# One-hots of two of a slab's five units: comparing row numbers with a column instead of an immediate

### Which function is being tuned?

```python
e = jnp.stack([tbl_0[ids[:, 0]], tbl_1[ids[:, 1]], ..., tbl_25[ids[:, 25]]], axis=1)   # [2048, 26, 128]
combined = jnp.concatenate([dense[:, None, :], e], axis=1)                            # [2048, 27, 128]
interactions = jnp.einsum('bfd,bgd->bfg', combined, combined)
iu, ju = jnp.triu_indices(27, k=1)
z = jnp.concatenate([dense, interactions[:, iu, ju]], axis=1)
h = jnp.concatenate([z, dense], axis=1)
h = jnp.maximum(h @ W_top1 + b_top1, 0.0)      # [2048, 512]
h = jnp.maximum(h @ W_top2 + b_top2, 0.0)      # [2048, 256]
y = h @ W_top3                                 # [2048, 1]
```

### What was edited?

DVE compares the row numbers of units 0 and 4 with a column of SBUF that holds k in every partition, where before it compared them with a constant in the instruction. GpSimd writes the columns once at the start, and DVE waits for them before its first one-hot. Units 1, 2 and 3 keep the constant.

```diff
+BY_COLUMN = (0, len(UNITS) - 1)
+        chunk_number = sb("chunk_number", [128, ROW_CHUNKS], f32)
+        chunk_number_made = sem("chunk_number_made")
...
             nc.gpsimd.iota(minus_first_row[:, :], pattern=[[1, 1]], base=0, channel_multiplier=-ROW_CHUNKS,
                            allow_small_or_imprecise_dtypes=True).then_inc(minus_first_row_made, 1)
+            nc.gpsimd.iota(chunk_number[:, :], pattern=[[1, ROW_CHUNKS]], base=0, channel_multiplier=0,
+                           allow_small_or_imprecise_dtypes=True).then_inc(chunk_number_made, 1)
...
                     nc.vector.tensor_scalar(hot[:, k, 0:n, :], hot_rows[:, first:first + n, :],
-                                            float(k), None, ALU.is_equal).then_inc(hot_made, 1)
+                                            chunk_number[:, k:k + 1] if u in BY_COLUMN else float(k), None,
+                                            ALU.is_equal).then_inc(hot_made, 1)
...
+            dve.wait_ge(chunk_number_made, 1)
             make_hot(FIRST, 0)
```

### Where does the old version spend its time?

How to read it: one execution, slowest core, us unless ns; L and a number is a source line. 1 busy time by engine, 2 the same in 40 slices (tenths; PEclk the granted TensorE clock), 3 DMA queues, 4 the chain that set the end, 5 groups by cost and what they waited for, 6 DMA issues and landing times.

```text
span 396.5 us, 8752 instructions
## 1 busy us (share of the span) xinstructions
PE 359.1 (91%) x3088; PEld 353.6 (89%) x3088; DVE 193.1 (49%) x518; ACT 162.3 (41%) x300; POOL 274.6 (69%) x279
## 2 busy tenths in 40 slices
PE   0656697999999999999999999999999999997977
PEld 0655697999999999999999999998999989996966
DVE  1469247674437740774267443774077533733032
ACT  2352366336433634255523643363524542253412
POOL 4777777777777777777777777777777777773000
PEclk9969599999999999999999999999999999998889
DMA  6999332533244322532253324432252125213020
GB/s 190 230 236 280 88 93 62 128 98 98 63 112 114 96 54 78 156 85 61 66 121 102 98 63 112 111 95 57 65 153 53 46 66 125 84 53 71 12 62 1
DMA packets 46978, 39.04 MB, mean 98 GB/s; under 512 B 33463, under 2 KB 39855, under 8 KB 46963
## 3 DMA queue, kind: packets, MB, share of 16 engines
q1 hardware_dynamic: 36220, 18.77, 19.1%
q0 software_dynamic: 8704, 17.84, 17.6%
q10 hardware_dynamic: 2038, 2.23, 2.3%
HBM read 33.06 MB, written 5.76 MB: 98 GB/s over the span
## 4 chain that ended last, share of the span: by engine, by line
POOL 57%; issue 19%; PE 9%; SPq 7%; DMA 6%; ACT 1%; POOLq 0%; DVE 0%; ACTq 0%
POOL rows L391 57%; SPq L288 5%; PE gram L712 4%; DMA hot_ids<-ids 3%; PE lookup L677 2%; DMA pair_products<-stage 1%; DMA inter<-pair_products 1%; DMA rows<-tbl,idx 1%; PE lookup L693 1%; PE lookup L736 0%; SPq L366 0%; PE lookup L737 0%; PE lookup L738 0%; POOLq L165 0%; SPq L314 0%
## 5 line engine op out<-in xcount | busy, mean ns | idle before, releaser
L391 POOL DMA_INDIRECT rows<-tbl,idx x272 | 273.8, 1007 | 86.3 <-issue 81.7
L677 PE MATMUL lookup<-hot,table_high 125*128 125x256 f32 x576 | 149.4, 298 | 17.7 <-DVE table_low L556 13.1
L551 DVE TENSOR_SCALAR hot<-hot_rows 128x512 fp32r<-128x512 f16 (+1 forms) x320 | 109.4, 409 | 102.8 <-PE lookup L677 93.6
L677 PE MATMUL lookup<-hot,table_low 125*128 125x256 f32 x576 | 145.6, 291 | 0.0
L677 PEld LDWEIGHTS lookup<-hot,table_high 125*128 125x128 f32 x576 | 115.0, 200 | 19.5 <-issue 13.1
L677 PEld LDWEIGHTS lookup<-hot,table_low 125*128 125x128 f32 x576 | 115.0, 200 | 0.0
L712 PE MATMUL gram<-emb 128*108 128x104 f32 x1024 | 102.7, 262 | 1.4 <-DVE emb L279 0.9
L712 PEld LDWEIGHTS gram<-emb 128*108 128x108 f32 x1024 | 101.6, 179 | 2.0 <-issue 2.0
L455 ACT COPY stage<-gram 108x416 f32<-108x416 f32 x128 | 64.7, 505 | 38.2 <-PE gram L712 38.2
L276 ACT COPY emb<-lookup 128x512 f32<-128x512 f32 (+1 forms) x40 | 21.8, 544 | 103.4 <-PE lookup L677 103.4
L693 PE MATMUL lookup<-ident,rows 128*128 128x128 f32 x272 | 38.4, 277 | 12.3 <-ACT emb L279 9.6
(11 more groups left out here) (73 smaller groups left out, 276.8 us busy)
## 6 DMA issues: line engine op xcount, KB each, us to landing
pair_products<-stage SPq DMA_DIRECT2D x28, 175.5 KB
rows<-tbl,idx POOLq DMA_INDIRECT x272, 2.6
raw<-tbl SPq DMA_DIRECT2D x5, 448.0 KB
hot_ids<-ids SPq DMA_DIRECT2D x8, 256.0 KB, 3.3
inter<-pair_products SPq DMA_DIRECT2D x16, 117.0 KB
raw<-tbl ACTq DMA_DIRECT2D x4, 448.0 KB
hot_ids<-ids SPq DMA_DIRECT2D x8, 192.0 KB
hot_ids<-ids SPq DMA_DIRECT2D x8, 128.0 KB, 3.4
```

Of the source, the lines that this page charges most:

```text
L391: nc.gpsimd.indirect_dma_start(rows[h][:, n * EMBED:(n + 1) * EMBED], None, tables[f], bass.IndirectOffsetOnAxis(idx[:, tile, f:f + 1], ax ...
L551: nc.vector.tensor_scalar(hot[:, k, 0:n, :], hot_rows[:, first:first + n, :], float(k), None, ALU.is_equal).then_inc(hot_made, 1)
L677: last = nc.tensor.matmul(lookup[fill % LOOKUP_BANKS][:, n * SLAB:(n + 1) * SLAB], part[t][:, k * EMBED:(k + 1) * EMBED], hot[0:ROW_PARTS, ...
```

### How fast was the old version?

| what | before |
|---|---|
| median of 3 runs | 396.16 us (395.32 to 396.7) |
| profiled execution: its own time, its span | 398.29 us, 396.5 us |
| busy share: PE, PE weight loads, POOL, DVE, ACT | 91%, 89%, 69%, 49%, 41% |
| chain that ended last | POOL 57%, issue 19%, PE 9% |
| gathers, L391 | 272, each 940 ns at least, 947 median, 1007 mean |
| one-hots, L551 | 320, 409 ns mean, 109.4 us busy |
| TensorE's waits for gathered rows | 2.5 us, 3 times, all in the last slab |

### What did the forecast say?

The prediction took GpSimd's gathers and TensorE as nearly tied, and summed 396.2 - 2.2 (gathers' gain) + 3.2 (unit 4's delay of TensorE) = 397.2 us; it forecast 397.0 us, 393.8 to 400.2 in 8 of 10 cases.

### Faster or slower?

The kernel now needs 1.2% more time.

The changed kernel takes 400.19 us (median of 4 runs, 399.73 to 403.56) against 396.01 for the kernel before: a ratio of 1.0124, 95% interval 1.0065 to 1.0182. It is slower by 4.2 us. The profiled execution took 399.73 us, its span 397.9 us. The profiled execution of the kernel before took 398.29 us, 2.3 us above the median, so the two spans differ by less than the medians. The difference lies behind the gathers: from the end of the last gather to the end of the span 34.8 us pass before and 32.0 after, with a mean granted TensorE clock of 0.85 and 0.93 there. The end of the gathers is therefore compared, and not only the span.

The account below looks back on a forecast made before the run.

Parts of the forecast that it names:

- GpSimd's gathers and TensorE nearly tie, with the gathers last: Whole kernel: GpSimd issues gathers without a break; TensorE waits for gathered rows only in the last slab, 2.5 us in all.
- the column form drops to one element a cycle and then holds nothing up: One-hot compares of units 0 and 4 on DVE: slower pace, GpSimd no longer held up, gathers 0.95 us instead of 1.09.
- the branch kept for the other case: Compares of units 0 and 4: if the column form keeps the faster pace, nothing moves and the time is 396.2 us.
- The gain of 4 us on the gathers, of which 2.2 could be used: Gathers beside units 0 and 4 end some 0.5 us earlier per slab, near 4 us; TensorE can use about 2.2.
- The price of 3.2 us on TensorE, through splits that follow unit 4: Unit 4 takes 2.8 us instead of 2.22, delaying pair-product splits; some 0.45 us reach TensorE in each of 7 slabs.
- The way to slower: Reading the column adds to each instruction: unit 4 takes 3.4 us, TensorE loses 1.0 us in 7 slabs, 401 us; slower 0.34.

### Why was the prediction wrong?

The change makes the kernel slower by 4.2 us, and the main cause is this: a compare of 512 elements with a column takes 482 ns where one with a constant takes 431, and GpSimd's gathers beside unit 0's longer compares are held up more, 6.1 us in all where it was 3.3. GpSimd issues 272 gathers with no more than 0.32 us between two, and the end of the last one sets the end of the kernel. It moved from 361.69 to 365.95 us, 4.26 us. With unit 0 alone on the column the kernel took 3.0 us more, with unit 4 alone no more.

1. **That GpSimd's gathers and TensorE nearly tie, with the gathers last** was right. With unit 0's compares nearly left out of the kernel before, the last gather ended 2.5 us earlier and the kernel took 392.84 us instead of 395.07. In the other direction there is no room: in the changed kernel TensorE waits for gathered rows nine times, at the end of every slab from the second on, 5.4 us in all, where before it waited three times, 2.5 us.

2. **That the column form drops to one element a cycle and then holds nothing up** is the step that failed. So did the branch kept for the other case, that at the faster pace nothing moves: the faster pace stayed, and the time still rose, because in that branch a fixed price on each compare was put at nothing. A pass of 8 compares went from 2.87 us to 3.25, not to twice that. With 416 elements instead of 512 the pass took 2.85 us, so 96 elements cost (3.25 - 2.85) / 8 = 0.05 us, about 0.5 ns each. VectorE's copy out of PSUM in the changed kernel takes 0.68 us for 512 elements and 0.28 for 128, about 1.0 ns each. Between 256 and 512 elements both forms of the compare grow by about 110 ns. So the column's compare keeps the pace of the constant's and costs some 50 ns more at both sizes. The Trainium skill says in "VectorE: DVE Perf Modes", section "What auto-detection actually checks", that an instruction with a single source in SBUF and its result in SBUF can take two elements a cycle over two ports, if its shapes allow. The trace agrees as to the pace, at half the copy's time an element; the ports it does not show. "SBUF — State Buffer", section "Who interferes with whom", of the Trainium skill says that `tensor_scalar` can enter such a mode and then contends with GpSimd. The trace agrees, with 1.27 us beside the column's compares for a gather that takes 0.94 alone.

3. **The gain of 4 us on the gathers, of which 2.2 could be used**, came out as a loss. Beside unit 0 the gathers of a steady slab were held up 0.83 us in place of 0.44. Over the eight slabs that made 6.1 us in place of 3.3. Another 1.5 us is one gather of the first slab that met VectorE's table splits, 2.66 us long where it had been 1.17; that this comes of the change is not shown. Beside unit 4 there was a gain, as forecast but small: a gather wholly within its pass took 0.95 us on the mean in place of 1.02. With only unit 0 on the column the kernel took 398.03 us against 395.07, a ratio of 1.0072 (1.0046 to 1.0099); with only unit 4, 394.79 (0.9976, 0.9937 to 1.0015). With units 0 to 3 on the column in all but the first slab, the last gather ended 9.4 us later in the profiled execution, and the median time rose by 6.6 us. With 208 of 256 samples, which gives the column's compares the constant's length, a gather beside them took 1.07 us again: it is the 50 ns more that counts there, and not the reading of the column.

4. **The price of 3.2 us on TensorE, through splits that follow unit 4**, was mis-sized. Behind the first slab unit 4's pass took 2.36 to 2.50 us, where 2.8 was reckoned and 2.06 to 2.22 measured before; the last slab's layer 1 lost 0.17 us, and with only unit 4 on the column six such waits came to 1.4 us. None of it was seen to reach the end: that run took 394.79 us, where the kernel before took 395.07.

5. **The way to slower** had half of the mechanism: reading a column adds to each compare. It led the extra time over TensorE, where it stays hidden, and not over GpSimd, where it counts. That the measured 400.19 us lies just within the range, which ends at 400.2, is luck: the upper part of the range stood for a delay of TensorE that did not come.

What stays open: how the 4.2 us divide. From the end of the 68th gather to the end of the last, six slabs, the changed kernel took 266.6 us, where four kernels without the longer compare of unit 0 there took 264.4 to 264.7; that is about 2 us. The other 2.3 us were there by the end of the 68th gather. Unit 0 by column in every slab, without unit 4, shows 2.5 us there, but in the first slab alone 0.5, and the change in all slabs but the first 0.6; why these do not add up is not known. The change in all slabs but the first gave a ratio of 1.0023 (0.9985 to 1.0062), unit 0 of the first slab alone 1.0019 (0.9989 to 1.0050); neither is clear of zero by itself. Open too is why 51 ns more in a compare double what a gather loses (from 0.16 to 0.33 us), and why the column's compares of 256 elements, though longer, hold up the gathers less than the constant's.

### What carries over to other kernels?

An instruction can cost most on an engine that does not run it. Where one engine issues without a break and its last piece sets the end, add up what every instruction on its neighbour takes from it: here 50 ns more in each of unit 0's 64 compares, 3.2 us on an engine that was busy half the time, made the kernel 3.0 us longer. Before a form is taken as slower per element but free of contention, measure its duration at two sizes; the slope tells its pace, and the rest is its fixed price.

### What did the runs show of the hardware that was not expected?

A compare of VectorE with a column of SBUF costs about 50 ns more than one with a constant (482 against 431 ns at 512 elements, 371 against 322 at 256), at the same pace per element: both grow by about 110 ns from 256 to 512. An indirect gather on GpSimd, 0.94 us alone, took 1.10 us on the mean within the constant's passes for unit 0 and 1.27 us within the column's of full length, but 1.07 us within the column's when these were cut to 416 elements. Within passes of 256 elements it was the other way round: 0.95 us beside the column's, 1.02 beside the constant's. Gathers beside VectorE's table splits, which read two inputs of 125x1024 elements, took up to 1.77 us in the kernel before and up to 2.66 in the changed one.
